# Attention passes as straight code instead of a counted loop

**Profiler page.** One profiled execution on the slowest core, in us unless ns is written; L12 is line 12 of the kernel. 1 busy time (PEld: TensorE's weight loads), 2 busy tenths in 40 slices (PEclk: granted clock), 3 DMA queues, 4 the chain that ended last, 5 costly groups with the idle time before them and its releaser, 6 DMA issues.

```text
span 1151.6 us, 18595 instructions
## 1 busy us (share of the span) xinstructions
PE 1083.1 (94%) x5076; PEld 819.9 (71%) x5076; DVE 869.6 (76%) x1756; ACT 584.1 (51%) x1094; POOL 335.9 (29%) x287
## 2 busy tenths in 40 slices
PE   5899999899999999989999999999998788999998
PEld 3688777677887767768777777887766446776786
DVE  6578868784888688748877885888587678888866
ACT  3256646663657556546646664756566342333212
POOL 2444116311331234123214511341210014444421
PEclk9899999999999999999999999999999899999999
DMA  7237754764667456727674666556445832333132
GB/s 250 73 76 155 149 98 96 157 133 87 128 123 149 88 137 126 140 58 146 121 146 83 151 133 111 114 121 129 100 83 113 195 85 69 74 64 81 36 94 77
DMA packets 396488, 131.06 MB, mean 114 GB/s; under 512 B 332924, under 2 KB 385660, under 8 KB 396380
## 3 DMA queue, kind: packets, MB, share of 16 engines
q1 hardware_dynamic: 393692, 124.98, 51.7%
q10 hardware_dynamic: 2688, 4.84, 1.1%
HBM read 52.17 MB, written 2.10 MB: 47 GB/s over the span
## 4 chain that ended last, share of the span: by engine, by line
PE 58%; DVE 21%; issue 9%; ACT 7%; DMA 2%; SPq 1%; DVEq 1%; ACTq 0%; POOL 0%
PE ps L1325 10%; PE ps L1326 10%; PE ps L1327 10%; DVE p L1111 4%; PE ps L1431 4%; PE ps L1433 4%; PE ps L1432 4%; ACT p L781 3%; PE ps L1444 3%; PE ps L1445 3%; PE ps L1446 3%; DVE znib L1236 3%; DVE rows L1089 2%; ACT rows L767 2%; PE ps L1552 2%
## 5 line engine op out<-in xcount | busy, mean ns | idle before, releaser
L1111 DVE SCALAR_TENSOR_TENSOR p<-rows,inv_up,p 128x128 f16<-128x128 f32 (+7 forms) x256 | 241.0, 962 | 71.6 <-ACT p L781 69.1
L767 ACT ACTIVATE rows<-rows,low 128x128 f32<-128x128 f32 (+7 forms) x256 | 196.2, 767 | 150.2 <-DVE low L1089 149.4
L781 ACT ACTIVATE p<-rows,inv_up 128x128 f16<-128x128 f32 (+7 forms) x256 | 191.4, 771 | 138.2 <-DVE inv_up L1104 136.0
L601 POOL TENSOR_SCALAR w_hi<-w_raw 128x512 fp32r<-128x512 f32 x72 | 56.3, 782 | 532.3 <-DMA w_raw<-w_qkv_dram 532.3
L1089 DVE CUSTOM_DVE_ANT_0 rows<-ps,sdist,consts 128x128 f32<-128x128 f32 (+7 forms) x256 | 199.2, 813 | 13.6 <-PE ps L1327 5.8
L1325 PE MATMUL ps<-k_hi,q_hi 128*128 128x512 f32 (+4 forms) x384 | 143.9, 375 | 17.7 <-DVE low L1089 14.4
L1325 PE MATMUL ps<-h_hi,w_hi 128*128 128x512 f32 x320 | 130.4, 408 | 9.0 <-DVE h_lo L973 5.1
L1327 PE MATMUL ps<-k_hi,q_lo 128*128 128x512 f32 (+4 forms) x384 | 132.8, 346 | 5.0 <-issue 5.0
L1326 PE MATMUL ps<-k_lo,q_hi 128*128 128x512 f32 (+4 forms) x384 | 132.5, 345 | 0.0
L1326 PE MATMUL ps<-h_lo,w_hi 128*128 128x512 f32 x320 | 128.2, 401 | 0.0
L1327 PE MATMUL ps<-h_hi,w_lo 128*128 128x512 f32 x320 | 127.5, 398 | 0.0
(11 more groups left out here) (141 smaller groups left out, 2167.5 us busy)
## 6 DMA issues: line engine op xcount, KB each, us to landing
w_raw<-w_qkv_dram SPq DMA_DIRECT2D x72, 256.0 KB, 3.1
wo_raw<-w_o_dram SPq DMA_DIRECT2D x8, 1024.0 KB, 5.8
wmod<-w_mod_dram ACTq DMA_DIRECT2D x4, 1024.0 KB, 8.8
q<-gate_q_dram SPq DMA_DIRECT2D x40, 64.0 KB, 2.3
q<-up_q_dram SPq DMA_DIRECT2D x40, 64.0 KB, 3.5
qd<-down_q_dram SPq DMA_DIRECT2D x10, 256.0 KB, 3.4
x<-x_dram SPq DMA_DIRECT2D x8, 256.0 KB, 4.1
wv_raw<-w_qkv_dram SPq DMA_DIRECT2D x8, 256.0 KB, 3.7
```

The source lines that it names most:

```text
L601: pool.tensor_scalar(w_hi[:, slot, :, :], w_raw[:, slot, :, :], 1.0, 1.0, ALU.mult, ALU.mult).then_inc(w_hi_done, 1)
L767: nc.scalar.activation(e, e, ACT.Exp, scale=-1.0, bias=low[:, i % 2, g:g + 1], accum_out=rowsum[:, i % 2, g:g + 1]).then_inc(exp_done, 1)
L781: nc.scalar.activation(pair_of(h, 0, w), row_of(h, w), ACT.Copy, scale=inv_up[:, i % 2, g:g + 1]).then_inc(p_hi_done, 1)
L1111: dve.scalar_tensor_tensor(out=pair_of(h, w, 2 * w), in0=row_of(h, w), scalar=inv_up[:, i % 2, g:g + 1], in1=pair_of(h, 0, w), op0=ALU.mul ...
```

**Timings so far.**

| what | before |
|---|---|
| time, median of 3 runs | 1149.89 us (1149.08 to 1151.08) |
| span of the profiled execution | 1151.6 us |
| TensorE busy (PE) | 1083.1 us, 94% |
| VectorE busy (DVE) | 869.6 us, 76% |
| ScalarE busy (ACT) | 584.1 us, 51% |
| GpSimd busy (POOL) | 335.9 us, 29% |
| instructions | 18595 |
| instruction queues q8 and q14 | 0.72 MB and 0.52 MB |
| idle of VectorE before `inv_up` L1104, 128x1, 100 to 800 us | 16.2 us, x109 |
| the same, 820 to 1000 us (last pass) | 2.4 us, x16 |

**Task.**

```python
sa, ca, ga, sb, cb, gb = (mod[:, 0], mod[:, 1], mod[:, 2], mod[:, 3], mod[:, 4], mod[:, 5])
h = _layernorm(x, axis=-1) * (1 + ca) + sa
x = x + ga * _L0_attn_ref(h, L0_attn_w_qkv, L0_attn_w_o)
h = _layernorm(x, axis=-1) * (1 + cb) + sb
x = x + gb * _L0_ffn_ref(h, ...)

# _L0_attn_ref
qkv = hidden_states @ w_qkv
scores = jnp.einsum('bqhgd,bkhd->bhgqk', q, k) * scale
bias = -slopes[:, :, None, None] * sqrt_dist
bias = jnp.where(rel[None, None] >= 0, bias, -jnp.inf)
attn = jax.nn.softmax(scores + bias[None], axis=-1)
out = jnp.einsum('bhgqk,bkhd->bqhgd', attn, v).reshape(B, S, NH * D)
return out @ w_o
```

**Patch.** On each of the five engines the loop over the first three passes becomes a Python loop, so that the three passes are written out as straight code; `it` is then a number, and waits and addresses are constants. In the code of the passes the calls of `alone` go. Nothing else is changed: the fourth pass, the feed-forward part and its own loops stay as they are. The diff, cut to its core (the other hunks do the same two things):

```diff
--- before.py
+++ after.py
@@ -454,7 +454,6 @@
                 if r >= RING - EARLY_USES:
 
                     sp.wait_ge(proj_done, it * NF + (last_group(r - RING) + EARLY + 1))
-                    alone(sp)
                 sp.dma_start(w_raw[:, slot, :, :], W3[:, :, bass.ds(columns(kind, hd, n, pair), P)]
                              ).then_inc(w_loaded[slot], 16)
 
...
@@ -517,7 +512,7 @@
                 if n == NT + 2 and not final:
                     load_wo(it + 1, A)
 
-            with sp.Fori(0, PAIRS - 1) as it:
+            for it in range(PAIRS - 1):
                 for n in range(UNITS):
                     unit(it, n, False)
             for n in range(UNITS):
@@ -597,30 +591,25 @@
             def split_use(it, r):
                 slot, count = (r + EARLY_USES) % RING, (r + EARLY_USES) // RING
                 pool.wait_ge(w_loaded[slot], it * (NU // RING * 16) + (count + 1) * 16)
-                alone(pool)
                 pool.tensor_scalar(w_hi[:, slot, :, :], w_raw[:, slot, :, :], 1.0, 1.0, ALU.mult, ALU.mult
                                    ).then_inc(w_hi_done, 1)
                 pool.wait_ge(w_hi_done, it * NU + (r + EARLY_USES + 1))
-                alone(pool)
                 pool.tensor_tensor(w_lo[:, slot, :, :], w_raw[:, slot, :, :], r32(w_hi[:, slot, :, :]),
                                    ALU.subtract).then_inc(w_ready, 1)
 
             def split_wo_lo(it, hd):
                 for g in range(G):
                     pool.wait_ge(wo_hi_done, it * (2 * G) + (hd * G + g + 1))
-                    alone(pool)
                     pool.tensor_tensor(wo_lo[:, g, :], wo_raw[:, g, :], r32(wo_hi[:, g, :]), ALU.subtract
                                        ).then_inc(wo_ready, 1)
 
             def split_wv(pair, hd):
                 pool.wait_ge(wv_loaded, pair * 32 + 32)
-                alone(pool)
                 pool.tensor_scalar(wv_hi[:, hd, :, :], wv_raw[:, hd, :, :], 1.0, 1.0, ALU.mult, ALU.mult
                                    ).then_inc(wv_hi_done, 1)
 
                 pool.wait_ge(wv_hi_done, pair * 2 + (hd + 1))
                 pool.wait_ge(w_max_step, pair * 2 + 1)
-                alone(pool)
                 pool.tensor_tensor(wv_lo[:, hd, :, :], wv_raw[:, hd, :, :], r32(wv_hi[:, hd, :, :]),
                                    ALU.subtract).then_inc(wv_ready, 1)
 
@@ -777,7 +766,6 @@
                     j, total, count = turn_of(b)
                     if b >= 0 or n >= UNITS:
                         act.wait_ge(rows_turned[j], it * (16 * total) + 16 * count)
-                alone(act)
                 nc.scalar.activation(pair_of(h, 0, w), row_of(h, w), ACT.Copy, scale=inv_up[:, i % 2, g:g + 1]
                                      ).then_inc(p_hi_done, 1)
 
...
@@ -1026,24 +1014,19 @@
             def bound_terms(pair):
 
                 dve.wait_ge(wv_loaded, pair * 32 + 32)
-                alone(dve)
                 dve.tensor_reduce(out=w_max[:, :, :], in_=wv_raw[:, :, :, :], op=ALU.max, axis=AXIS.X,
                                   apply_absolute_value=True).then_inc(w_max_step, 1)
                 dve.wait_ge(w_max_step, pair * 2 + 1)
-                alone(dve)
                 dve.tensor_tensor(v_terms[:, :], w_max[:, 0, :], w_max[:, 1, :], ALU.max).then_inc(w_max_step, 1)
                 dve.wait_ge(w_max_step, pair * 2 + 2)
-                alone(dve)
                 dve.tensor_tensor(v_terms[:, :], v_terms[:, :], h_bound[:, :], ALU.mult).then_inc(v_terms_ready, 1)
 
             def bound(pair, bank):
 
                 dve.wait_ge(v_sum_done, pair + 1)
-                alone(dve)
                 dve.tensor_reduce(out=v_bound[:, 0:1], in_=ps[:, bank, 0:KT], op=ALU.add, axis=AXIS.X
                                   ).then_inc(v_bound_read, 1)
                 dve.wait_ge(v_bound_read, pair + 1)
-                alone(dve)
                 dve.tensor_scalar(v_bound[:, 1:2], v_bound[:, 0:1], 1.0 / V_TOP, TINY, ALU.mult, ALU.max
                                   ).then_inc(v_bound_step, 1)
 
...
@@ -1507,7 +1487,7 @@
                     attend(it, n)
                     output_product(it, n)
 
-            with pe.Fori(0, PAIRS - 1) as it:
+            for it in range(PAIRS - 1):
                 for n in range(UNITS):
                     unit(it, n, False)
             for n in range(UNITS):
```

More of the change, by code:

```diff
@@ L647, in unit @@
                     scale_wo(it + 1, A)
-            with pool.Fori(0, PAIRS - 1) as it:
+            for it in range(PAIRS - 1):
                 for n in range(UNITS):
@@ L846, in unit @@
                     out_hi(it, n)
-            with act.Fori(0, PAIRS - 1) as it:
+            for it in range(PAIRS - 1):
                 for n in range(UNITS):
@@ L1206, in unit @@
                     add_product(it, n, final)
-            with dve.Fori(0, PAIRS - 1) as it:
+            for it in range(PAIRS - 1):
                 for n in range(UNITS):
```

**Outcome.** The kernel now needs 1.5% less time.

The changed kernel takes 1132.91 us (median of 4 runs, 1131.53 to 1134.96), the kernel before 1150.49 us in the same comparison: a ratio of 0.985, 95% interval 0.983 to 0.987. The fourth pass calls the same functions as the other three, so its increments are gone too, though it was straight code before.

What follows compares the result with a forecast made beforehand. The prediction took TensorE to bound the changed part. Gaps 5.0 us, plus 1.5 us from increments and constants, less 1.0 us given back, made 5.5 us saved: 1144.4 us, range 1138.5 to 1149.5.

Steps and rivals of the forecast that it cites:

- TensorE bounds it, so only its idle time can be won, 17.3 us between 100 and 810 us: In the changed part, about 75 to 945 us, TensorE is nearly always busy; only its 17.3 us idle can be won.
- 5.0 us for two gaps: At TensorE's two jumps back to the loop's top, gaps of 2.22 and 2.8 us; straight code should lose both.
- The gap is an instruction fetch that comes late: Gaps in mid-product, the first within ten matmuls of TensorE's jump, released only by issue, look like instructions fetched late.
- What closes gives 1 us back: VectorE and ScalarE catch up in TensorE's gaps; closing these takes that slack away and gives 1 us back.
- Constants and dropped increments shorten the chains little, 1.5 us: In TensorE's 12.3 us of waits for VectorE (low, o_lo, v_bound), dropped increments and constant waits win 1.5 us.
- Straight code should not fetch more: On the instruction queues, 0.72 + 0.52 MB: loops are fetched again every pass, so straight code should fetch no more.
- The rival in which straight code stalls behind the transposes: Fetches come late behind transposes; three more 2.5 us gaps in each pass would make it 1152 us; chance of slower 0.08.

**Why the prediction was wrong.**

The direction was right and the mechanism half right; the size was a third of what came. The changed kernel took 1132.9 us, 17.6 us less than before, where 1144.4 us were forecast. The main cause is two parts of similar size. With all loops written out and the increments kept the kernel took 1141.35 us beside 1147.63 us of the kernel before, a ratio of 0.993; without the increments as well the ratio is 0.985. So the straight code gave 6 to 8 us, and the dropped increments the other 9 to 11 us, where the forecast had 5.0 less 1.0 us for the gaps and 1.5 us for increments and constants together.

- **"TensorE bounds it, so only its idle time can be won, 17.3 us between 100 and 810 us."** The bound was right, the list was short by two items. First, at each jump a stretch of 3.4 us at the lower clock followed, which counts as busy. The forecast took 5.0 us for two gaps, while TensorE's timeline lost 9.3 us there: 5.3 us idle, some 3.4 us in products at 1.2 GHz, starting 0.43 us apart instead of 0.23, and the rest in late starts. Second, the list ends at 810 us, though the part that the change touches ends near 945 us. In the last pass, from 840 to 960 us, TensorE waited 15.1 us more for VectorE:

```profile
PE ps L1325 <- DVE low L1089: 10.0, 4, 2.9
PE ps L1444 <- DVE o_lo L1117: 5.1, 2, 3.5
```

- **"The gap is an instruction fetch that comes late."** Right. With TensorE's code moved by 32 instructions the gap of 2.22 us became 0.44 us, and in the kernel before a transfer of TensorE's instructions landed 1.3 to 1.4 us before TensorE went on behind each of the two gaps. With the code so moved the time stayed the same within noise, for the next reason.
- **"What closes gives 1 us back."** This was somewhat small. With all loops straight and the increments kept, TensorE's waits for VectorE came to 14.1 us where they had been 12.3 us, in one profile each. With TensorE's loop alone straight much more came back: the kernel gained only 3.9 us, since VectorE pauses for 3.10 us behind its own jump, which TensorE's gap had hidden; TensorE then waited for `o_lo` and `q_lo` (low parts that VectorE makes) in the next two units. The forecast read the gap as one engine's. The trace of the kernel before did show VectorE's pause: at the second jump it is idle for 2.75 us, released by nothing but issue, and the forecast has no term for it.
- **"Constants and dropped increments shorten the chains little, 1.5 us."** This step failed most. It rested on the gap between the reciprocal and `inv_up`, the factor that ScalarE needs for the weights: 0.15 us in the loop and 0.15 us in the straight last pass. That comparison holds the increments fixed: both have `alone` between the wait and the work. It shows rightly that constants bring nothing (0.15 us still with all loops straight), and nothing about the increments. Without them the gap is 0.034 us, and that to ScalarE's weights falls from 0.14 to 0.035 us. The weights are made for 256 pairs of a head and a tile of rows, and where VectorE runs a little behind TensorE, in the units with many keys, it counts: TensorE's waits for `v_bound` fell from 3.9 to 0.4 us. The twelve such units of the first three passes took TensorE 164.3 us before and 159.8 us after, and the last five units of the fourth pass, which was straight before, 71.7 and 66.4 us. With the loops written out and the increments kept they took 166.9 and 72.2 us, so both falls go with the increments. With the increments put back on VectorE alone the kernel is at a ratio of 0.988, on the others alone at 0.986; why either costs so much less than both is open.
- **"Straight code should not fetch more."** Right: 0.92 MB after, 1.24 MB before. The rival in which straight code stalls behind the transposes did not come: between 100 and 795 us no issue gap is left on TensorE. Its price did not add up: 1152 us is what three gaps of 2.5 us in all would make, and three in each of three passes would make some 1167 us.

The profile of the kernel before flatters the change. It was taken in a run 2.9 us slower than the median, and that of the kernel after in one 0.9 us faster, so the profiled spans differ by 21.7 us and the medians by 17.6 us. Stretches of 3.4 us at the lower clock in the first 70 us and behind 850 us differ from profile to profile; each costs about 1.7 us, an estimate from its half clock. The busy time of TensorE fell by 9.1 us in the profiles, some 3.4 us of it at the jumps, and most of the rest is such stretches.

**What to carry to other kernels.**

A comparison between a looped and a straight part tells only of what differs between them: list what both still have before taking it for the price of the change. A short gap of TensorE is priced with the granted clock behind it and with what the other engines did in it, and a jump is best taken out of every engine's program at once: with TensorE's alone gone, VectorE's own pause took back 5.8 of the 9.3 us. An instruction between a wait and the work that it guards costs on every hand-over of a chain that is near to binding, here 0.11 us each.

**What the runs showed of the hardware.**

- A pause of TensorE behind a loop's jump depends on where its code lies: 2.22 us, and 0.44 us with the same code 32 instructions further. It is also shorter, 1.6 us, where the other engines have neither loops nor the extra increments. It ended 1.3 to 1.5 us after a transfer of 16,384 bytes on TensorE's instruction queue.
- VectorE paused 2.75 to 3.40 us behind its own jump, also where its data was ready (3.10 us); that this too is a late fetch is not shown.
- The granted clock fell to 0.50 for 3.4 us at the jumps' idle times of 2.2 and 2.8 us, and stayed at 1.00 behind those of 1.6 us in the same place. The length of the idle time alone does not decide it: in the kernel after it stayed at 1.00 (216 to 220 us) behind a wait as long as the first:

```profile
216.34 0.41 PE L1305 MATMUL ps<-k_hi,q_hi 128*128 128x384 f32 x1 [2.22 <-DVE low L1070]
```

- A semaphore increment of its own between a wait and the instruction that it guards delayed the hand-over by 0.11 us on VectorE and on ScalarE; a wait against a register's value instead of a constant delayed nothing that the gaps show.
